# Row-block graph layer: neighbouring parts of a piece turned by one instruction, 66 split tiles instead of 60

## The edit

Every piece is now described as a list of steps, and the parts of a step are turned by one VectorE instruction: 19 turns in a block instead of 30, up to six tiles wide. The turned tiles of a piece lie side by side in 26 places (a third of a block), each at its own column position. Six parts of a block are D instead of four, 16 are P as before, and the whole tiles drop from 18 to 12 in eight parts. P has four high buffers of its own, D has one. The low of a D part is made two steps after its turn (for the last piece, in the next block), and TensorE takes the parts of a piece in the order W, D, P. Some small operations (statistics, left-over columns) move to other pieces. The core of the diff:

```diff
-SLOTS = 8
-ONES = 2
-HIGHS = 5
 PART = 3
-PIECE = 7
-KINDS = [
-    [("W", 3), ("P", 3)], [("D", 3), ("W", 1), ("P", 3)], [("P", 3), ("W", 1), ("P", 3)], [("W", 3), ("P", 3)],
-    [("P", 3), ("P", 3)], [("D", 3), ("W", 1), ("P", 3)], [("D", 3), ("W", 1), ("P", 3)], [("W", 3), ("P", 3)],
-    [("P", 3), ("P", 3)], [("D", 3), ("W", 1), ("P", 3)], [("P", 3), ("W", 1), ("P", 3)], [("W", 3), ("P", 3)],
+P_HIGHS = 4
+D_HIGHS = 1
...
+PIECES_OF = [
+    [[("W", 3)], [("P", 3)]], [[("D", 3)], [("W", 1), ("P", 3)]], [[("P", 3), ("P", 3)]], [[("D", 3)], [("W", 1), ("P", 3)]],
+    [[("P", 3), ("P", 3)]], [[("D", 3)], [("W", 1), ("P", 3)]], [[("W", 3), ("P", 3)]], [[("D", 3)], [("W", 1), ("P", 3)]],
+    [[("P", 3), ("P", 3)]], [[("D", 3)], [("W", 1), ("P", 3)]], [[("P", 3), ("P", 3)]], [[("D", 3)], [("W", 1), ("P", 3)]],
 ]
 EARLY = (26, 28)
 FIRST_LOADS = (12, 17, 21, 25)
-LAG = 2
...
+STATS = 4
+DEVIATION = 6
+SCALES = 8
...
+    LOW_AFTER = {PARTS[p][4] + 2: p for p in ON_DVE if PARTS[p][4] + 2 < NT}
+    LATE = [p for p in ON_DVE if PARTS[p][4] + 2 >= NT]
+    BY_PE = sorted(range(NP), key=lambda p: (PARTS[p][0], "WDP".index(PARTS[p][1]), p))
...
-        TILES = SLOTS * PART + ONES
-        sb("slots", [P, TILES, G, Q])
-        adjT = nc.alloc_sbuf_tensor_at("adjT", [P, TILES, G, Q], FP32, offset=base)
-        lows = nc.alloc_sbuf_tensor_at("lows", [P, TILES, G, Q], FP32R, offset=base)
-        raw = [sb(f"raw{s}", [P, G, PIECE * Q]) for s in range(RAWS)]
-        high = [sb(f"high{s}", [P, PART, G, Q], FP32R) for s in range(HIGHS)]
+        sb("slots", [P, WIDTH, G, Q])
+        adjT = nc.alloc_sbuf_tensor_at("adjT", [P, WIDTH, G, Q], FP32, offset=base)
+        lows = nc.alloc_sbuf_tensor_at("lows", [P, WIDTH, G, Q], FP32R, offset=base)
+        raw = [sb(f"raw{s}", [P, G, AHEAD[s] + PIECES[s][2] * Q]) for s in range(RAWS)]
+        high_p = [sb(f"high_p{s}", [P, PART, G, Q], FP32R) for s in range(P_HIGHS)]
+        high_d = [sb(f"high_d{s}", [P, PART, G, Q], FP32R) for s in range(D_HIGHS)]
...
+        def place(k, lo, hi):
+            return PIECES[k][1] + lo, PIECES[k][1] + hi
+        def wait_place(eng, n, k, lo, hi):
+            if is_first(n) and k < PER:
+                a, b = place(k, lo, hi)
+                over = [s for s in range(SECTIONS) if FEAT_AT[s] < b * TILE and FEAT_AT[s + 1] > a * TILE]
                 if over:
                     eng.wait_ge(featT_done, IN_SECTION[over[-1]])
-            elif PARTS[before][1] == "W":
-                eng.wait_ge(whole_used, nb * NW + WHOLE.index(before) + 1)
-            else:
-                eng.wait_ge(split_used, nb * NS + USE[SPLIT.index(before)] + 1)
+                return
+            old, nb = (k - PER, n) if k >= PER else (k - PER + NPC, n - 1)
+            there = [p for p in BY_PE if PARTS[p][0] == old and PARTS[p][2] < hi and PARTS[p][3] > lo]
+            for kind in ("W", "P", "D"):
+                mine = [p for p in there if PARTS[p][1] == kind]
+                if mine:
+                    wait_used(eng, nb, mine[-1])
...
                         s = SPLIT.index(p)
-                        pe.wait_ge(high_done, n * NS + s + 1)
+                        if kind == "P":
+                            i = ON_POOL.index(p)
+                            pe.wait_ge(p_high, n * NL + i + 1)
+                            high = high_p[i % P_HIGHS]
+                        else:
+                            i = ON_DVE.index(p)
+                            pe.wait_ge(d_high, n * ND + i + 1)
+                            high = high_d[i % D_HIGHS]
                         for b in range(PART):
-                            add(h_high[:, s, b, :], high[s % HIGHS][:, b, :, :], first=(at == 0 and b == 0))
-                            add(h_low[:, s, b, :], high[s % HIGHS][:, b, :, :])
-                        wait_low(pe, n, s)
+                            add(h_high[:, s, b, :], high[:, b, :, :], first=(at == 0 and b == 0))
+                            add(h_low[:, s, b, :], high[:, b, :, :])
+                        wait_low(pe, n, p)
                         for b in range(PART):
-                            last = add(h_high[:, s, b, :], lows[:, place(p)[0] + b, :, :], final=(at == NP - 1 and b == PART - 1))
-                        last.then_inc(split_used, 1)
+                            last = add(h_high[:, s, b, :], lows[:, first + b, :, :], final=(at == NP - 1 and b == PART - 1))
+                        last.then_inc(p_used if kind == "P" else d_used, 1)
...
-                for s, p in enumerate(SPLIT):
-                    k, kind, _, _ = PARTS[p]
-                    act.wait_ge(turned, n * NP + p + 1)
-                    source = d_turn[:, :, 0:g, :] if kind == "D" else adjT[:, place(p)[0]:place(p)[1], 0:g, :]
-                    last_of_piece = s == NS - 1 or PARTS[SPLIT[s + 1]][0] != k
-                    if last_of_piece:
+                for p in SPLIT:
+                    k, kind, lo, hi, step = PARTS[p]
+                    if p == 0 or p - 1 not in SPLIT or PARTS[p - 1][4] != step:
+                        act.wait_ge(turned, n * NT + step + 1)
+                    if step + 1 == STEP_ENDS[k] and p == min(q for q in SPLIT if PARTS[q][4] == step):
                         if k < NPC - RAWS:
                             load_piece(act, k + RAWS, row, rows, (2, 3))
                         elif rows == ROWS:
                             nxt = (N - TAIL, TAIL) if isinstance(n, int) and n == NB - 2 else (row + ROWS, ROWS)
                             load_piece(act, k + RAWS - NPC, *nxt, (2, 3))
-                    wait_high(act, n, s)
-                    nc.scalar.activation(high[s % HIGHS][:, :, 0:g, :], source, ACT.Copy).then_inc(high_done, 1)
-                    if not last_of_piece:
+                    if kind == "P":
+                        i = ON_POOL.index(p)
+                        a, b = place(k, lo, hi)
+                        wait(act, p_used, n * NL + i + 1 - P_HIGHS)
+                        nc.scalar.activation(high_p[i % P_HIGHS][:, :, 0:g, :], adjT[:, a:b, 0:g, :], ACT.Copy).then_inc(p_high, 1)
+                    else:
+                        i = ON_DVE.index(p)
+                        wait(act, d_used, n * ND + i + 1 - D_HIGHS)
+                        nc.scalar.activation(high_d[i % D_HIGHS][:, :, 0:g, :], d_turn[:, :, 0:g, :], ACT.Copy).then_inc(d_high, 1)
+                    if p + 1 < ENDS[k]:
                         continue
+                    if k == 0:
+                        split_left(n, rows)
...
+            def turn(t, rows, n):
                 g = rows // Q
-                k, kind, lo, hi = PARTS[p]
+                k, lo, hi = STEPS[t]
                 dve.wait_ge(raw_loaded[k % RAWS], (n * (NPC // RAWS) + (k // RAWS + 1)) * (16 * NQ))
-                if kind == "D":
-                    if is_first(n) and SPLIT.index(p) == ON_DVE[0]:
+                here = [p for p in range(NP) if PARTS[p][4] == t]
+                if here[0] in ON_DVE:
+                    i = ON_DVE.index(here[0])
+                    if is_first(n) and i == 0:
                         dve.wait_ge(h_biased, NP)
-                    wait(dve, low_by_dve, n * len(ON_DVE) + ON_DVE.index(SPLIT.index(p)))
+                    wait(dve, low_by_dve, n * ND + i)
                     dst = d_turn[:, 0:hi - lo, 0:g, :]
                 else:
-                    wait_slot(dve, n, p)
-                    dst = adjT[:, place(p)[0]:place(p)[1], 0:g, :]
+                    wait_place(dve, n, k, lo, hi)
+                    a, b = place(k, lo, hi)
+                    dst = adjT[:, a:b, 0:g, :]
                 at = AHEAD[k]
                 nc.vector.transpose(dst, raw[k % RAWS][:, 0:g, at + lo * Q:at + hi * Q].rearrange("p g (b i) -> p b g i", i=Q)).then_inc(turned, 1)
...
+            def low_part(p, rows, n):
                 g = rows // Q
-                wait_slot(dve, n, SPLIT[s])
-                dve.wait_ge(high_done, n * NS + s + 1)
-                nc.vector.tensor_tensor(lows[:, place(SPLIT[s])[0]:place(SPLIT[s])[1], 0:g, :], d_turn[:, :, 0:g, :],
-                                        high[s % HIGHS][:, :, 0:g, :].bitcast(FP32), ALU.subtract).then_inc(low_by_dve, 1)
+                k, _, lo, hi, _ = PARTS[p]
+                i = ON_DVE.index(p)
+                wait_place(dve, n, k, lo, hi)
+                a, b = place(k, lo, hi)
+                dve.wait_ge(d_high, n * ND + i + 1)
+                nc.vector.tensor_tensor(lows[:, a:b, 0:g, :], d_turn[:, :, 0:g, :],
+                                        high_d[i % D_HIGHS][:, :, 0:g, :].bitcast(FP32), ALU.subtract).then_inc(low_by_dve, 1)
...
-                for p in range(NP):
-                    if not (is_first(n) and p < ENDS[0]):
-                        turn_part(p, rows, n)
-                        if p == 0:
+                for t in range(NT):
+                    k = STEPS[t][0]
+                    if not (is_first(n) and k == 0):
```

(118 more changed lines are left out.)

4 lines of the change are left out of this document (1 added, 3 removed).

## What the kernel has to compute

```
h   = item_feat @ W_item.T + b_item            # 10000 x 128
b   = x @ W_user.T + b_user                    # 10000 x 128
y   = x + relu(adj @ h + b)                    # adj: 10000 x 10000, fp32
out = (y - mean(y)) / sqrt(var(y) + 1e-5)      # over the 128 features of a row
```

## Where the time went without the edit

| | kernel before |
|---|---|
| time, median of three runs | 1217.86 us (1217.11 to 1219.15) |
| time of the profiled execution | 1216.14 us |
| its span | 1214.2 us |
| TensorE busy, 300 to 600 us | 299.85 of 300 us |
| VectorE busy, 300 to 600 us | 276.52 of 300 us |
| GpSimd busy, 300 to 600 us | 282.85 of 300 us |
| ScalarE busy, 300 to 600 us | 167.19 of 300 us |
| VectorE's waits for ScalarE, 300 to 900 us (10.2 blocks) | 27.6 us at the left-over columns, 16.3 us at the low of D |
| adj and other traffic, 300 to 900 us | 357 GB/s, 8.7 to 9.2 us from a load's issue to its landing |
| granted TensorE clock, 300 to 900 us | 1.00 of full speed |

### One profiled run, no edit

One profiled execution on the slowest core, in us unless ns is written; L12 is line 12 of the kernel. 1 busy time (PEld: TensorE's weight loads), 2 busy tenths in 40 slices (PEclk: granted clock), 3 DMA queues, 4 the chain that ended last, 5 costly groups with the idle time before them and its releaser, 6 DMA issues.

```text
span 1214.2 us, 17415 instructions
## 1 busy us (share of the span) xinstructions
PE 1189.9 (98%) x4779; PEld 857.7 (71%) x4779; DVE 1080.0 (89%) x994; ACT 672.8 (55%) x635; POOL 1108.2 (91%) x348
## 2 busy tenths in 40 slices
PE   8899999999999999999999999999999999999996
PEld 7566767676767676767777776767676777776786
DVE  3889989898989898989899898989898989898974
ACT  5554655555555555555555656565555556565643
POOL 4789999999999999999999989898989999999995
PEclk9999999999999999999999999999999999999999
DMA  8999999999999999999999999999999999999983
GB/s 210 346 360 354 361 354 364 351 361 358 356 358 354 356 362 356 354 353 368 350 357 352 366 352 358 348 370 342 369 345 361 350 363 352 359 354 355 351 233 102
DMA packets 513206, 416.61 MB, mean 343 GB/s; under 512 B 16992, under 2 KB 508176, under 8 KB 513180
## 3 DMA queue, kind: packets, MB, share of 16 engines
q1 hardware_dynamic: 261636, 210.92, 54.3%
q10 hardware_dynamic: 251544, 205.37, 51.7%
HBM read 411.10 MB, written 5.12 MB: 343 GB/s over the span
## 4 chain that ended last, share of the span: by engine, by line
PE 52%; POOL 26%; issue 13%; DVE 3%; SPq 2%; ACT 1%; ACTq 1%; DMA 1%; POOLq 0%; DVEq 0%
PE acc L388 50%; POOL lows L322 26%; DVE adjT L587 2%; SPq L271 2%; ACTq L279 1%; DMA raw<-in_adj_dram 1%; ACT high L532 1%; PE acc L424 1%; PE y_ps L380 0%; PE xT_ps L371 0%; SPq L279 0%; PE acc L425 0%; DVE lows L593 0%; ACT xy L497 0%; DVE stats L617 0%
## 5 line engine op out<-in xcount | busy, mean ns | idle before, releaser
L322 POOL TENSOR_TENSOR lows<-adjT,high 128x1536 fp32r<-128x1536 f32 (+1 forms) x320 | 1086.9, 3435 | 72.8 <-ACT high L532 72.7
L587 DVE STREAM_TRANSPOSE adjT<-raw 128x1536 f32<-128x1536 f32 (+3 forms) x520 | 737.8, 1465 | 1.0 <-DMA raw<-in_adj_dram 0.3
L532 ACT ACTIVATE high<-adjT 128x1536 fp32r<-128x1536 f32 (+1 forms) x320 | 462.9, 1459 | 469.4 <-issue 187.6
L388 PE MATMUL acc<-high,h_high 128*128 128x512 f32 (+1 forms) x1200 | 544.3, 455 | 1.6 <-ACT high L532 1.6
L388 PE MATMUL acc<-high,h_low 128*128 128x512 f32 (+1 forms) x1200 | 463.5, 387 | 0.0
L388 PE MATMUL acc<-lows,h_high 128*128 128x512 f32 (+1 forms) x1200 | 336.9, 389 | 6.2 <-POOL lows L322 5.8
L388 PE MATMUL acc<-adjT,h_full 128*128 128x512 f32 (+1 forms) x720 | 335.6, 584 | 0.0
L388 PEld LDWEIGHTS acc<-high,h_high 128*128 128x128 f32 x1200 | 226.0, 188 | 88.1 <-issue 43.7
L388 PEld LDWEIGHTS acc<-high,h_low 128*128 128x128 f32 x1200 | 226.2, 189 | 84.5 <-issue 45.5
L388 PEld LDWEIGHTS acc<-lows,h_high 128*128 128x128 f32 x1200 | 221.3, 188 | 61.6 <-POOL lows L322 16.5
L388 PEld LDWEIGHTS acc<-adjT,h_full 128*128 128x128 f32 x720 | 134.3, 190 | 91.1 <-issue 76.3
(11 more groups left out here) (51 smaller groups left out, 245.1 us busy)
## 6 DMA issues: line engine op xcount, KB each, us to landing
raw<-in_adj_dram ACTq DMA_DIRECT2D x228, 448.0 KB, 9.1
raw<-in_adj_dram SPq DMA_DIRECT2D x228, 448.0 KB, 8.8
raw<-in_adj_dram ACTq DMA_DIRECT2D x228, 384.0 KB, 9.3
raw<-in_adj_dram SPq DMA_DIRECT2D x209, 384.0 KB, 9.3
raw<-in_adj_dram SPq DMA_DIRECT2D x19, 416.0 KB, 8.3
xy<-in_x_dram SPq DMA_DIRECT2D x19, 256.0 KB, 8.0
out_dram<-xy ACTq DMA_DIRECT2D x19, 256.0 KB, 8.5
raw<-in_adj_dram SPq DMA_DIRECT2D x12, 252.0 KB, 5.0
```

The costliest lines, as they stand in the source:

```text
L322: nc.gpsimd.tensor_tensor(lows[:, lo:hi, 0:g, :], adjT[:, lo:hi, 0:g, :], high[s % HIGHS][:, :, 0:g, :].bitcast(FP32), ALU.subtract).then_ ...
L388: return nc.tensor.matmul(total, weights, moving[:, 0:g, :].rearrange("p g i -> p (g i)"), start=first, stop=final)
L532: nc.scalar.activation(high[s % HIGHS][:, :, 0:g, :], source, ACT.Copy).then_inc(high_done, 1)
L587: nc.vector.transpose(dst, raw[k % RAWS][:, 0:g, at + lo * Q:at + hi * Q].rearrange("p g (b i) -> p b g i", i=Q)).then_inc(turned, 1)
```

## Forecast, written ahead of the run

TensorE's work was taken as the bound: 1.15 us saved in each of 19.5 blocks, 22 us, gives about 1195 us; 6 us of lost gain and 1 us at the end make 1202 us, 8 in 10 between 1192 and 1220.

## On the chip

Slower: a run takes 5.0% more time than it did.

| | before | changed |
|---|---|---|
| median | 1217.78 us (6 runs, 1217.11 to 1219.15) | 1302.98 us (6 runs, 1269.25 to 1335.96) |
| ratio | | 1.050, 95% interval 1.041 to 1.059 |
| profiled execution, its span | 1216.14, 1214.2 us | 1316.61, 1314.8 us |

What follows compares the result with a forecast made beforehand.

Steps and rivals of the forecast that it cites:

- Loads must rise from 357 to some 364 GB/s; VectorE waited for none.: Loads in the middle: the faster pace needs some 364 GB/s instead of 357, and VectorE waited for no loads before.
- own work sets the pace: TensorE in the middle: busy 299.85 of 300 us at granted clock 1.00, so its work was taken to set the pace.
- 17 us of each 300 as free on GpSimd: GpSimd in the middle of the kernel before: 17 us of each 300 counted as free time.
- the 22 us: TensorE's saving over the whole run: 1.15 us a block times 19.5 blocks, which would give about 1195 us.
- 57.65 us a block and 0.3 us of loss: Block pace: TensorE's work down from 58.8 to 57.65 us, with 0.3 us lost to jitter, wider turns and the single D buffer.
- VectorE's 56.0 us: VectorE's work in a block without its waits: from 54.2 to about 56.0 us, two lows more and eleven turns fewer.
- the 1.6 us saved by eleven turns fewer: VectorE's turns in a block: each turn fewer saves its fixed part of 144 ns, 1.6 us in all.
- The forecast's way to the slow side: VectorE's 4.3 us a block of waits for ScalarE stay: 60.3 us a block, about 1247 us; chance of slower 0.14.
- a cost of a few tenths of a us: Single D buffer, with jitter and wider turns releasing parts later: together 0.3 us a block, 6 us in all.

## Review

### Why the prediction was wrong

The main cause: in the changed kernel ScalarE reaches the issue of its half of every load late, 1.6 us after the turn that frees the buffer on average and up to 3.8 us, where it was 0.16 us before; with late halves the rate of the loads falls, from 349 to 310 GB/s within the run against a steady 357 before, and VectorE comes to wait for loads, 49.8 us in the 600 us from 300 to 900, where it waited for none before. Three numbers show it. With half of the bytes the changed kernel took 1203.57 us. With ScalarE's half moved ahead of the work that delayed it, and nothing else of the change undone, it took 1214.42 us instead of 1302.98. And the kernel before, with SyncE's half started some 2.9 us late by choice, took 1312.08 us instead of 1217.57.

**The step that failed: "Loads must rise from 357 to some 364 GB/s; VectorE waited for none."** The forecast of 1202 us took the absence of waits for room and put the loads at no cost. Of the 101 us between 1202 and 1302.98 us, 89 went when ScalarE's loads were moved ahead. The rate itself was not out of reach: with less work for TensorE and GpSimd, the loads of the kernel before, on time at both queues, brought 358 to 364 GB/s, and VectorE waited for none of them. What the forecast left out is the time at which ScalarE comes to its issues, which the change moves. In ScalarE's order of instructions the high of a D part stands ahead of the load, and the normalising with its store stands ahead of another; the trace shows such a turn end at 210.39 us and ScalarE's half start at 214.17, behind a high, the normalising and the store. In the run with half of the bytes ScalarE waited 13 us a block for TensorE to free the single D buffer, and its half of the loads was late there too, by 0.9 us against SyncE's.

The late start itself does not grow in the changed kernel, it stays at 1.4 to 1.8 us from block to block. What grows is the time that an issue holds ScalarE, from 0.99 us at the median (120 to 300 us) to 2.26 us (900 to 1150 us). At the beginning the loss has another face: a block already takes 60.0 to 60.8 us from the second block on, while from 120 to 300 us VectorE waits for loads for 1.6 us only and 5.0 us for ScalarE's highs of D. How much of it comes from ScalarE being held and how much from the loads was not separated.

The Trainium skill, page "DMA: Bandwidth & Descriptors", section Specifications, gives about 358 GB/s as one core's share of HBM. The traces here agree within 2%: 357 in the kernel before and 358 in the changed kernel with its loads on time, 364 in the best stretch of 300 us.

**That TensorE's "own work sets the pace" was wrong too.** TensorE was busy for 299.85 of 300 us, but the ends of matmuls are modelled and can hide short waits. With one whole tile of a block left out, 0.86 us of TensorE's work, the kernel before took 1217.08 us, no change (ratio 0.9997, 0.9987 to 1.0006). In the chain of work that ended last TensorE has 52% and GpSimd 26% in the kernel before, 7% and 56% without that tile: GpSimd's path was about as long. The forecast counted 17 us of each 300 as free on GpSimd, but these are its waits for ScalarE's highs (34.2 us in 600, beside 565.5 us of work). So the 22 us could not be counted from TensorE's passes alone.

**The pace of the engines, 57.65 us a block and 0.3 us of loss, came out** where the loads don't bind: with half of the bytes a block took 57.9 us and the whole 1203.57 us, against 1202 forecast. The change does make the engines' work shorter. That TensorE sets this pace is not shown: VectorE is busy for 98% of it, and GpSimd for 288.8 of 300 us (before: 282.9) with waits for ScalarE in the rest. As VectorE's work came out a microsecond longer than forecast and just fitted, the number is in part luck. It also started from 58.8 us a block (600 us over 10.2 blocks), where the starts of the loads give 58.95.

**VectorE's 56.0 us were too small by about one.** Busy for 295.3 of 300 us at 57.9 us a block, it works 57.0 us a block. The term that was mis-sized is the 1.6 us saved by eleven turns fewer, 144 ns each. Four turns in a row of the kernel before, 1740 ns each, take 6.74 us and not 6.96:

```profile
604.55 6.74 DVE L587 STREAM_TRANSPOSE adjT<-raw 128x1536 f32<-128x1536 f32 x4
```

Neighbouring turns overlap by some 75 ns, so half of the fixed part was hidden already. An estimate from these rows: a turn fewer saves about 70 ns, and eleven save 0.8 us.

**The forecast's way to the slow side was not the one taken.** It had VectorE's waits for ScalarE stay, for 1247 us. They shrank to 4.7 us in 600 us; what came instead are the waits for loads and ScalarE's own issues. The single D buffer was named as a cost of a few tenths of a us. The run with half of the bytes shows a larger one, that it keeps ScalarE from its loads; a second D buffer was not tried.

**Where the gain went with the loads on time:** they bring 356 to 358 GB/s and a block takes 58.8 us, hardly less than the 58.95 before. The 11 us between 1214.42 and 1203.57 come with the other half of the bytes. Little of it is seen as waiting: VectorE waits 5.6 us in 600 us for loads, and none with half of the bytes. What holds the rate at 358 there is not shown, as 364 was reached elsewhere.

**Open:** how a late half slows the loads, and why the rate goes on falling while the lateness stays the same. In the packets of the trace those of 896 bytes take 41 ns at the median before and 48 to 49 ns from 600 to 1200 us in the changed kernel, and the 64 completions of a piece spread over 11 to 12 us instead of 4. Being out of step is not needed, as with both halves late but in step it was worse (1498.98 us); nor is asking for more than the loads can bring, as with 15/16 of the bytes and late halves the rate fell from 342 to 300 GB/s (1239.89 us). Nothing run here shows what in the memory or the engines that move the data makes the packets longer.

### What to carry to other kernels

An engine that issues loads is part of their path: before work or a wait is put ahead of an issue in its order, look in the timeline at how long after the freeing instruction each queue starts, and issue first. That nobody waits for loads says nothing of a kernel in which they start later: the loads that fell from 349 to 310 GB/s had brought 357 in the kernel before. Halving the bytes of the loads, with everything else in place, tells in one run whether they hold the kernel up, by landing late or by the time that their issues take.

### What the runs showed of the hardware

- Two queues with loads of the same size brought 357 GB/s and one queue alone 226 to 232 (the changed kernel with all loads on SyncE, 1833.88 us); packets of 896 bytes took 41 and 68 to 71 ns at the median. The Trainium skill, page "DMA: Bandwidth & Descriptors", section "Issuing engines are not separate DMA queues", says that starting transfers from several engines saves only the time of the issue; with these rows of 768 and 896 bytes the measurement says otherwise, and it decides.
- A load's issue can hold its engine for long: 0.32 us at the least, 1.66 us at the median and 5.24 us at the most on ScalarE in the changed kernel. It is no sign of a low rate by itself: with the loads on time, at 356 to 358 GB/s, the median was 0.41 us on ScalarE and 1.91 us on SyncE.
- The DMA share of the profile reads 1.09 to 1.11 at 357 GB/s as at 304, so a full share does not say what rate is reached.
